# Seven banks in place of two, and another order of VectorE's merges, behind an expert loop

**Trace summary.** The page is one execution under the profiler, slowest core; times in us unless marked ns, Lnnn a source line. Parts: engine busy times, 40 slices in busy tenths (PEclk is TensorE's granted clock), DMA queues, the critical chain, the costliest instruction groups (busy, mean ns, idle before and its releaser), DMA issues.

```text
span 545.8 us, 8211 instructions
## 1 busy us (share of the span) xinstructions
PE 523.6 (96%) x3015; PEld 355.7 (65%) x3015; DVE 257.5 (47%) x681; ACT 167.5 (31%) x344; POOL 226.8 (42%) x221
## 2 busy tenths in 40 slices
PE   6899999899999999999999999999999999999975
PEld 3445544445466878778778787787787787864422
DVE  1877779999912323323313323233233233336851
ACT  5766697776121212112112121121121121210000
POOL 4062154664161245445454455355355455452000
PEclk9999999999999999999999999999999999999988
DMA  9956286879455699999999999999999999888972
GB/s 297 375 194 243 91 273 225 301 219 409 162 165 204 202 330 341 344 325 345 340 307 315 352 296 335 345 292 351 352 295 356 353 308 358 242 133 238 383 292 82
DMA packets 53997, 155.17 MB, mean 284 GB/s; under 512 B 7296, under 2 KB 8832, under 8 KB 52416
## 3 DMA queue, kind: packets, MB, share of 16 engines
q1 hardware_dynamic: 34192, 109.47, 53.7%
q0 software_dynamic: 16320, 40.39, 30.7%
q10 hardware_dynamic: 3440, 4.72, 2.4%
HBM read 116.28 MB, written 38.28 MB: 283 GB/s over the span
## 4 chain that ended last, share of the span: by engine, by line
PE 67%; DMA 12%; DVE 11%; issue 4%; SPq 2%; ACT 2%; POOL 1%; POOLq 0%; DVEq 0%; ACTq 0%
PE bank L878 30%; PE bank L892 9%; PE bank L765 6%; DMA out<-y,table 5%; PE bank L867 5%; PE bank L899 5%; PE bank L747 5%; PE bank L651 4%; DMA raw_down<-in_sh_down 3%; DMA gu_w<-out 2%; DVE x L1168 2%; DVE bn L1171 1%; DVE ones_hi L1233 1%; PE bank L639 1%; SPq L342 1%
## 5 line engine op out<-in xcount | busy, mean ns | idle before, releaser
L878 PE MATMUL bank<-gxT,gu_w 128*128 128x128 f32 x1536 | 182.1, 275 | 0.0
L878 PEld LDWEIGHTS bank<-gxT,gu_w 128*128 128x128 f32 x1536 | 176.5, 192 | 0.3 <-issue 0.3
L1391 DVE TENSOR_TENSOR hidT<-bank,eg 64x128 f32<-64x128 f32 x192 | 55.7, 290 | 185.6 <-ACT eg L1109 183.9
L574 POOL DMA_INDIRECT out<-y,table x33 | 52.1, 1580 | 112.4 <-DVE y L1400 85.8
L747 PE MATMUL bank<-xnT,upT 128*128 128x512 f32 x192 | 88.3, 598 | 1.5 <-DVE shid L1273 0.8
L1099 ACT ACTIVATE gxT<-bank 128x512 f32<-128x512 f32 x64 | 38.2, 597 | 127.0 <-PE bank L867 127.0
L580 POOL DMA_INDIRECT gx<-rows_dram,table x64 | 63.0, 984 | 27.3 <-issue 15.5
L574 POOL DMA_INDIRECT odd_sum<-y,table x31 | 49.0, 1581 | 50.3 <-DMA odd_sum<-y,table 44.4
L1109 ACT ACTIVATE eg<-bank 128x256 f32<-128x256 f32 x64 | 24.6, 384 | 135.6 <-PE bank L878 135.6
L892 PE MATMUL bank<-dn_w,hidT 128*128 128x512 f32 x128 | 65.6, 594 | 0.5 <-DVE hidT L1391 0.5
L747 PEld LDWEIGHTS bank<-xnT,upT 128*128 128x128 f32 x192 | 34.3, 190 | 37.7 <-issue 33.4
(11 more groups left out here) (174 smaller groups left out, 434.9 us busy)
## 6 DMA issues: line engine op xcount, KB each, us to landing
gu_w<-in_gate_up SPq DMA_DIRECT2D x64, 768.0 KB, 9.6
dn_w<-in_down SPq DMA_DIRECT2D x32, 768.0 KB, 11.1
x<-in_x SPq DMA_DIRECT2D x4, 1024.0 KB, 14.2
feat_dram<-feat SPq DMA_DIRECT2D x16, 256.0 KB, 3.3
out<-shid SPq DMA_DIRECT2D x8, 512.0 KB
odd_sum<-shid SPq DMA_DIRECT2D x8, 512.0 KB
rows_dram<-rows ACTq DMA_DIRECT2D x4, 1024.0 KB, 9.5
gu_w<-out SPq DMA_DIRECT2D x4, 1024.0 KB, 9.2
```

The lines of the kernel that those rows point to most:

```text
L574: pool.indirect_dma_start(sums[lane(e)], bass.IndirectOffsetOnAxis(ap=table[:, e:e + 1], axis=0), y[:, e % YB, :], None, compute_op=ALU.ad ...
L878: last = nc.tensor.matmul(GU[e % 2][:, m * P:(m + 1) * P], gu_w[:, e % U, c, m * P:(m + 1) * P], gxT[:, e % 2, c, :], start=(c == 0), stop ...
L1391: last = nc.vector.tensor_tensor(hidT[h[1], q % 3, h[0], :], GU[v][u[1], u[0] * P:(u[0] + 1) * P], eg[g[1], g[0] * P:(g[0] + 1) * P], ALU. ...
```

**Timings so far.**

| what | value |
|---|---|
| time, median of 3 | 547.76 us |
| the profiled execution: its own time | 549.1 us |
| its span | 545.8 us |
| TensorE matmul busy | 523.6 us (96%) |
| VectorE, ScalarE, GpSimd busy | 257.5, 167.5, 226.8 us |
| chain that ended last | TensorE 67%, DMA 12%, VectorE 11% |
| last two of 40 slices: TensorE busy, granted clock (tenths) | 7 and 5; 8 and 8 |
| the other slices: granted clock (tenths) | 9 in each |

**Reference program.**

```python
x = x + xattn(ctx, layernorm(x), ...)             # two graph attention layers
xn = layernorm(x)
scores = softmax(xn @ gate_w.T); w, idx = top_k(scores, 6)
hid = silu(g) * u                                 # g, u = split(gx @ gate_up[e])
routed = zeros.at[tokens of e].add((hid @ down[e]) * w)
shared = silu(xn @ sh_gate.T) * (xn @ sh_up.T) @ sh_down.T
return x + routed + shared
```

**Patch.** The late units take seven banks by turns. The first late unit and the first on each bank wait for what used the bank before, or, where a bank served the expert loop, for the end of the loop's reads. VectorE's order after the loop changes: all four sums of graph 2 come first, and each product `shared_up` of graph 3 stands at another place among the merges.

```diff
-        UP = bank[1:3]
+        UP = (*bank[1:3], bank[6], bank[0], bank[7], bank[3], bank[4])
...
         def bank_of(u):
-            return 0 if EARLY <= u < total_units - LATE else seq[u][1] % 2
+            if u < total_units - LATE:
+                return 0 if u >= EARLY else seq[u][1] % 2
+            return (u - total_units + LATE) % len(UP)
...
                 def bank_free(u):
                     before = bank_before(u)
-                    if bank_of(u) and u - 2 < total_units - LATE <= u:
+                    if u >= total_units - LATE and (before is None or bank_of(u) == 1):
+
+                        pe.wait_ge(hid_ready, E)
+                        pe.wait_ge(gxT_ready, E)
                         pe.wait_ge(y_ready, E)
...
-                    nc.scalar.activation(sg[:, m % 2, :], UP[0][:], ACT.Silu).then_inc(sg_ready, 1)
+                    nc.scalar.activation(sg[:, m % 2, :], UP[bank_of(seq.index((b, 2 * s)))][:], ACT.Silu).then_inc(sg_ready, 1)
...
                 last = B - 1
-                shared_down(2 * TB)
-                shared_down(2 * TB + 1)
-                shared_down(2 * TB + 2)
+                for t in range(2 * TB, 3 * TB):
+                    shared_down(t)
                 merge(1, 0)
-                shared_down(2 * TB + 3)
                 merge(1, 1)
+                shared_up(last, 0)
                 merge(1, 2)
-                shared_up(last, 0)
                 merge(1, last)
+                shared_up(last, 1)
                 merge(0, 0)
                 merge(0, 1)
-                shared_up(last, 1)
                 merge(0, 2)
+                shared_up(last, 2)
                 merge(0, last)
-                shared_up(last, 2)
                 for t in range(last * TB, NT):
                     shared_down(t)
```

**Forecast.** The prediction took TensorE and VectorE's in-order queue to bound the stage after the expert loop in turn. An earlier start of 2.4 us and 1.8 us from the clock summed to 4.2 us, so 543.6 us, range 542.2 to 545.8.

**Outcome.** The edit hardly moved the run time (-0.41%).

Timed in turns, the kernel before took 545.74 us (median of 14 runs, 544.1 to 548.92) and the changed one 543.92 us (14 runs, 543.25 to 545.5). The ratio is 0.9959, with a 95% interval of 0.9944 to 0.9973: 0.41% or 2.2 us faster (the two medians themselves lie 1.82 us apart). The first three runs of before, with their median of 547.76 us, are among these 14 and lie in their upper half.

A forecast was written before the change was run, and what follows sets the result against it.

The forecast's parts named there:

- TensorE and VectorE bound the stage in turn, and the place of the last product in VectorE's queue sets TensorE's pause: After the expert loop: two queues bound in turn; the last product, behind the last merge, made TensorE stand 2.97 us.
- The last down units start 2.4 us earlier: Last graph: with its last product ahead of the last merge, TensorE starts the down units near 524.4, not 526.8.
- The steps behind it: VectorE's new order: second product ends near 517.0, three merges near 523.7, last product near 524.4; pause about 1.2 us.
- Another 1.8 us from a clock that no longer falls behind the pause: Last 24 matmuls: 12.27 us at a partly halved clock would become about 10.4 us after the shorter pause.
- a pause of 1.40 us early in the kernel showed no fall: Ground for expecting full clock after the shortened pause: an early 1.40 us pause lay in a slice without lower clock.
- The time, 543.6 us: Whole kernel: 4.2 us saved gives 543.6 us; 545.4 us if the clock falls all the same.
- The chances: Whole kernel: faster by over 0.5% 0.76, within 0.5% 0.20, slower by over 0.5% 0.04.
- Seven banks in place of two worth about 0.5 us: Up units of the last graph: 48 matmuls would end near 523.2 in place of about 523.8.
- The last product's place as the source of nearly all of the gain: VectorE's queue after the expert loop: the last product ahead of the last merge brings 2.4 us and another 1.8 us.

**Why the prediction was right in its time and forecast twice the gain.**

The main cause of the measured gain of 0.41% (ratio 0.9959, 0.9944 to 0.9973) is VectorE's order. Before, the second and the last product of the last graph stood in VectorE's queue behind merges `merge(0, b)`, which take 2.29 us each and wait for loads of the second sum (the one in `out`, loaded only when the last expert has been added). TensorE stood still for the last product 2.97 us in one trace of the kernel before, 2.47 us in another, 1.12 us after the change; for the second 0.37 and 0.31 us, and not at all after it. The new order alone, on two banks, gives a ratio of 0.9951 (0.9930 to 0.9973) and the same time from the start of TensorE's first late unit to the end of VectorE's last sum (the stage), 43.59 us; the seven banks alone give 1.0016 (0.9988 to 1.0043).

- **TensorE and VectorE bound the stage in turn, and the place of the last product in VectorE's queue sets TensorE's pause: right.** With the last product alone put back behind the last merge, in the changed kernel, the pause was 3.33 us and the kernel was slower than before (ratio 1.0053, 1.0029 to 1.0077).
- **The last down units start 2.4 us earlier: right for the trace it was read from** (2.48 us against the first trace of before), **and too large for another.** In a second trace of the same kernel they start 34.21 us into the stage, against 32.29 us after the change: 1.92 us. The steps behind it hold: after the change the second product waits for TensorE, three merges follow in 6.68 us, and the pause is 1.12 us where 1.2 us was forecast.
- **Another 1.8 us from a clock that no longer falls behind the pause: this is the step that failed.** It was taken from one execution of the kernel before as if it held for all, in which the clock stood at 0.50 behind the pause and the last 24 matmul instructions took 12.27 us. After the change they take 10.57 us, so the size was right for an execution with a fall, 1.70 us. The reason given for a clock that stays up after the change, that a pause of 1.40 us early in the kernel showed no fall, does not hold either: at the same place in the trace of another execution a pause of 1.52 us was followed by a clock of 0.50, and eight matmul instructions took 5.14 us in place of 3.60 us. The last units did run at 1.00 in both traces of the changed kernel, behind 1.12 us; that the shorter pause is the reason is likely, but not shown.

  As for the kernel before, its second trace has a pause of 2.47 us, no half clock behind it and 10.57 us for the same instructions. Of 85 executions of the kernel before, 21 have a mean clock of 0.995 or less (as 0.993 in the first trace); the other 64 have 0.996 or more. By that share the term is worth about 0.4 us on average, not 1.8 us (a rough estimate: 21 of 85 of 1.7 us, where a mean clock of 0.995 or less is taken as the sign of this fall; the mean is over the whole execution, and falls elsewhere count in it). With 1.92 us for the earlier start that makes 2.3 us, near the 2.2 us measured. Filling the pause with work for nothing left no execution of ten with a mean clock under 0.996 and moved the time by nothing that can be measured (ratio 1.0000, 0.9980 to 1.0021): that rules out 1.8 us in all executions, and leaves 0.4 us open. Where the fall is common it does cost: with the last product alone put back, eight of ten executions have a mean clock of 0.995 or less, and in the trace the last 24 instructions take 13.29 us, though they start no later than before (34.49 us into the stage).
- **The time, 543.6 us, against 543.92 us measured: right by luck, as two errors cancel.** The forecast took 4.2 us from 547.76 us. Over 14 runs the kernel before takes 545.74 us, 2.0 us less, and the change saves 2.2 us, 2.0 us less than forecast. The first three runs and the profiled one, of 549.1 us, were among its longer executions. The chances leaned the wrong way for the same reason: faster by over 0.5% was given 0.76, and the measured 0.41% belongs to the case that was given 0.20.
- **Seven banks in place of two worth about 0.5 us (said beside the sum, and no term of it): wrong.** The gap in the up units does go with the banks alone, but the time does not (ratio 1.0016), because TensorE then waits longer for the last product. With the new order the gap goes on two banks too: TensorE's 48 up instructions take 20.76 us without an idle moment, since the second product comes early enough to free its bank. The Trainium skill, "Perfetto Trace Analysis", section "Optimizing Tensor Performance", advises that independent groups of matmuls rotate through different PSUM banks, so that reading one out overlaps the next group. The traces here show what that brings when the reader's queue is the limit: a gap of 0.31 to 0.37 us moved to the next wait.
- **The last product's place as the source of nearly all of the gain: half right.** Exchanged alone with the last merge it gives 0.9991 (0.9966 to 1.0016): the pause falls to 0.78 us, but TensorE now stands 0.75 us before the last up unit, as the second product is still behind two merges, and the stage takes 44.26 us. With both products moved, and nothing else, the trace has the stage of the whole change (43.59 us) and the ratio is 0.9970 (0.9943 to 0.9996). The two ratios come from two chips and their intervals overlap, so it is the traces that tell these two kernels apart.

The gain shows in the spread as well. On the one chip with spans of both, those of 19 executions of before go from 541.9 to 546.2 us with a median of 543.4 us, those of ten of the changed kernel from 540.7 to 542.6 us with a median of 541.6 us: the longest execution has lost 3.6 us, the shortest 1.2 us. The new order takes the second product off the loads of the second sum, and leaves only three merges ahead of the last one.

What stays open is whether the remaining moves, all four of VectorE's sums of graph 2 first and the first product ahead of the first sum's third merge, do anything. With both products moved, two of ten spans were at 544.9 and 546.3 us; the changed kernel on the same chip had none over 542.6 us.

**What to carry to other kernels.**

In an engine that works through its queue in order, as VectorE does here, put the operation that another engine waits for ahead of those that wait for a load, and look for all of its kind: moving one of two only moves the wait. Before pricing a wait that ends with a transfer, or a fall of the clock behind it, look at a second execution: one trace shows one draw, and here its own time, 549.1 us against a median of 547.76 us, already said that it was a long one. More banks help only where the bank is what the engine waits for; ask what releases the next thing behind it.

**What the hardware showed that was not expected.**

The clock can fall late. In the first trace of before TensorE stood from about 523.8 to 526.8 us, ran at a granted clock of 1.00 between 527 and 528, and only then at half:

```profile
527.00:528.00 1.00, 1.00 (x3) 0.48 (x3) 0.00 (x0) 0.00 (x0) 0.00 (x0) 1.00 0.99 418
528.00:529.00 1.00, 1.00 (x2) 0.34 (x1) 0.00 (x0) 0.00 (x0) 0.00 (x0) 0.51 0.51 213
```

In the changed kernel with the last product put back behind the last merge it fell while TensorE still stood, within the pause of 3.33 us:

```profile
525.00:526.00 1.00, 0.00 (x0) 0.00 (x0) 1.00 (x2) 0.00 (x0) 0.00 (x0) 0.61 0.99 418
526.00:527.00 1.00, 0.48 (x1) 0.48 (x2) 0.47 (x1) 0.00 (x0) 0.00 (x0) 0.50 0.98 418
```

Nor does the length of the pause decide it: early in the kernel, ahead of the same instructions, the clock fell behind a pause of 1.52 us in one trace and stayed up behind one of 2.25 us in another. So the fall comes in some executions of the same stage and not in others: none behind 2.47 us in one trace, one behind 2.97 us in another of the same program, and a mean clock of 0.995 or less in 21 of 85 executions with the old order, in 8 of 10 with the last product put back in the changed kernel, in 1 of 24 with the whole change. The Trainium skill, "TensorE: Matmul & The Clock Gate", section "Part 1: The HAM clock gate", gives two states of the clock, 1.2 and 2.4 GHz. The traces agree: the stretches stand at 0.50 or 1.00, and a value between comes where a row holds some of each (in the row of 0.61 it is 0.50 from 525.25 us on). The same section says that the point at which the clock rises at a kernel's start varies from run to run. That the fall varies too is what the two traces of one program show here.
